# Three units of stored-mask steps open at once at the end of a two-hop graph layer

## The chip, the cores and the metric

The kernel runs on the 8 cores of one Trainium2 chip. The metric is the device time in microseconds of the slowest core. Cores do not talk to each other: each works on one half of the rows and on 64 of the 256 features.

## The reference

A graph layer with attention over a random 0/1 adjacency of 8192 x 8192, cut to what matters:

```python
h = relu(layernorm(x))                                  # 8192 x 256
e = leaky_relu(h @ a[:F] + (h @ a[F:]).T, 0.2)
U = softmax(where(adj > 0, e, -9e15), axis=1)
rowsum = sum(0.5 * U * U, axis=1)
prop = U @ h                                            # first hop
feat = soft_threshold(mix(h, prop - h * rowsum[:, None], coe[2]), 1e-6)
pu = U @ feat                                           # second hop
odd = coe[0] * (feat - coe[3] * pu) + (1 - coe[0]) * h0
out = x + coe[1] * (pu + (feat - coe[3] * pu) * rowsum[:, None]) + (1 - coe[1]) * odd
```

`coe` is the sigmoid of five given numbers. A row without a neighbour would take the mean over all rows, which the kernel carries along as `empty` times a mean.

## The kernel before

The exponential of a leaky ReLU of a sum falls into two products, one for each sign of the sum. So each hop is two masked products: the masks (adjacency and sign) are fp8 tiles that TensorE holds as weights, and the values, scaled by a factor of the column, stream through as fp16 in a high and a low part.

Each core computes the first hop for all 8192 rows in its 64 features, in 12 blocks: 4 blocks of 1024 rows of the other half, then 8 blocks of 512 rows of its own half. A block's adjacency comes in chunks of 128 x 4096 (128 chunks in all). ScalarE and VectorE turn a chunk into two masks, TensorE multiplies. When a block is through, ScalarE copies its sums out of PSUM (`take_sums`), and GpSimd computes from them the block's rows of `feat` and the second hop's values `w2` (`features(b)`, 40 operations, lines 1120 to 1183).

The second hop is wanted for the core's own rows alone. For an own block r, TensorE multiplies the same masks at once with those columns whose `feat` is known by then: all of the other half, and own blocks before r. That is unit n = r, for n from 0 to 7. For own columns that aren't known yet, VectorE packs the masks, one bit each (`pack`), and when the last chunk is through they are unpacked (`unpack(k)`: four VectorE operations from one packed chunk) and multiplied: these are the 36 steps of `STEPS`, each for a pair of row block r and column block rj >= r, 32 matmuls on masks of one of six slots. The steps of row block r are unit n = 8 + r. Before, the order of the steps is written by `BATCHES`: row blocks 0 and 1 together with column blocks 0 to 5, then their column blocks 6 and 7, then row blocks 2 to 7 one after the other. A step with rj = 7 needs `feat` of the last own block, that is the end of `features(11)`. Ahead of the first such step (`F_STEP`, step 12) TensorE also sums `feat` over all rows (line 1066) for the mean; VectorE reduces that (lines 942 and 945).

A unit's products stand in two PSUM banks (`unit_bank`: 4 and 5, or 6 and 7, in turn). ScalarE copies them out in two operations (`take_unit`, line 638), and `combine` makes of them a part of the output: for n < 8 the factors and the row, for n >= 8, the finals, the rows' output, which SP stores. Before, GpSimd does combines 0 to 6 and finals 0 and 1; VectorE does combine 7 and finals 2 to 7. Each final first adds the mean (lines 407 and 409), then the unit's sums (411 to 416). The rows of x and h0 (`add_rows`, three operations, lines 1190 to 1194) are added by GpSimd for r = 0 to 6 ahead of `features(11)`, and inside combine 7 for the last.

Each engine goes through its program in order, with waits on semaphores between them. VectorE's end of the program sets what follows what there: unpack k waits for the steps of unpack k - 6, and a final is put between two unpacks:

```python
for k in range(len(BATCHES)):
    unpack(k)
    if k == closes[0] + 2:
        ...
        combine(dve, GROUPS - 1, "v_comb_chain")
    for r in range(POOL_FINALS, GROUPS):
        if k == closes[r] + UM_SLOTS:
            combine(dve, GROUPS + r, "v_comb_chain")
```

Of the kernel before, what the change touches and what calls it, by code (L numbers as in the profile page):

```python
# [24 lines left out]
ALU = mybir.AluOpType  # L25
ACT = mybir.ActivationFunctionType
AX = mybir.AxisListType

NCORES = 8
P = 128  # L30
N, F = 8192, 256
HALVES, FGROUPS = 2, 4
FO = F // FGROUPS
# [25 lines left out]
PK_SLOTS = 4  # L59
UM_SLOTS = 6  # L60
THIRD = NCH2 + CPB_B + 4
POOL_FINALS = 2


UR, UT = IB_B, IB_B // P
# [6 lines left out]
def known(r, rj):  # L72

    return rj <= r - 1
# [17 lines left out]
HOMES = [("w2", 0), ("um", 0), ("um", 1), ("um", 2), ("um", 3), ("f1row", 0), ("f1row", 1), ("kept", 0), ("kept", 1),  # L92
         ("pk", 0), ("pk", 1), ("h", 0), ("pk", 2), ("pk", 3), ("pk", 0), ("pk", 1), ("h", 1), ("pk", 2), ("pk", 3), ("h", 2)]
STORED = [n for n, home in enumerate(HOMES) if home in HOMES[n + 1:]]
BATCHES = [(r, g) for gs in (range(CPO - 1), range(CPO - 1, CPO)) for r in range(2) for g in gs]
BATCHES += [(r, g) for r, g in sorted(PACKS) if r >= 2]
STEPS = [(k, r, 2 * g + i) for k, (r, g) in enumerate(BATCHES) for i in range(2) if not known(r, 2 * g + i)]
F_STEP = min(d for d, (k, r, rj) in enumerate(STEPS) if rj == GROUPS - 1)

LAST_SLOTS = [(2 * NCH1 - ADJ_SLOTS + i - 14) % ADJ_SLOTS for i in range(ADJ_SLOTS)]  # L100
# [1 line left out]

def steps_to(k):

    return sum(1 for step in STEPS if step[0] <= k)


ALPHA, EPS, THRESH = 0.2, 1e-5, 1e-6
# [96 lines left out]
def build_program():  # L205
# [14 lines left out]
    with es:  # L220
# [128 lines left out]

        def unit_bank(n):  # L350

            return 4 + 2 * (n % 2)

        def hop2_parts(n):

# [6 lines left out]

        def combined(n):

            if n < GROUPS - 1:
                return S["comb_done"], n + 1
            if n == GROUPS - 1:
                return S["v_comb_done"], 1
            r = n - GROUPS
            return (S["final_done"], r + 1) if r < POOL_FINALS else (S["v_final_done"], r - POOL_FINALS + 1)  # L370

        steps_of = {"comb_chain": 0, "v_comb_chain": 0}

        def combine(eng, n, chain):

            part, r = divmod(n, GROUPS)
            sl = slice(OT + r * UT, OT + (r + 1) * UT)  # L380
            so, lo = unit_sums(n)
            ts = slice(0, UT) if chain == "comb_chain" else slice(UT, 2 * UT)
            ta, tb, cu, row = t1[:, ts, :], t2[:, ts, :], d1[:, ts], feat_own[:, r * UT:(r + 1) * UT, :]

            def then(op):
                steps_of[chain] += 1
                op.then_inc(S[chain], 1)
                eng.wait_ge(S[chain], steps_of[chain])

            if part == 0:  # L390

                eng.wait_ge(S["post_done"], OB + r + 1)
                then(eng.tensor_scalar(cu, ki[:, sl], nc3, c1, ALU.mult, ALU.add))
                for factor in (pr, ppr, empty):
                    then(eng.tensor_tensor(factor[:, sl], factor[:, sl], cu, ALU.mult))
                then(eng.tensor_tensor(row, row, spread(ki[:, sl], UT), ALU.mult))
                if r == GROUPS - 1:
                    eng.wait_ge(xh_in[1], 32)
                    then(eng.tensor_scalar(tb, xh_of(r)[1], k0, None, ALU.mult))
                    then(eng.tensor_tensor(row, row, tb, ALU.add))  # L400
                    then(eng.tensor_tensor(row, row, xh_of(r)[0], ALU.add))
            else:

                eng.wait_ge(*combined(r))
                eng.wait_ge(S["rows_done"], min(r + 1, GROUPS - 1))
                eng.wait_ge(S["f_mean_done"], 2)
                then(eng.tensor_tensor(tb, f_mean[:, :].unsqueeze(1).broadcast_to([P, UT, FO]), spread(empty[:, sl], UT),
                                       ALU.mult))
                then(eng.tensor_tensor(row, row, tb, ALU.add))
            eng.wait_ge(S["taken_done"], 2 * (n + 1))  # L410
            then(eng.tensor_tensor(so, so, lo, ALU.add))
            eng.sem_inc(S["added_done"], 1)  # L412
            then(eng.tensor_tensor(ta, so[:, :, 0, :], spread(pr[:, sl], UT), ALU.mult))
            then(eng.tensor_tensor(tb, so[:, :, 1, :], spread(ppr[:, sl], UT), ALU.mult))
            then(eng.tensor_tensor(ta, ta, tb, ALU.add))
            then(eng.tensor_tensor(row if part == 0 else o_sb[:, r, :, :], row, ta, ALU.add))
            eng.sem_inc(combined(n)[0], 1)

# [101 lines left out]
        def _(act):  # L520
# [104 lines left out]
            def take_unit(n):  # L625

                if n < GROUPS:
                    act.wait_ge(S["mm_done"], block_end(OB + n))
                else:
                    act.wait_ge(S["step_done"], steps_to(BATCHES.index((n - GROUPS, CPO - 1))))  # L630
                if n < 2:
                    act.wait_ge(S["post_done"], OB)
                if n >= 1:
                    act.wait_ge(S["added_done"], n)
                if n >= 2:
                    act.wait_ge(*combined(n - 2))
                for to, part, scale in zip(unit_sums(n), hop2_parts(n), (2.0, 2.0 / LO)):
                    act.activation(to, part, ACT.Copy, scale=scale).then_inc(S["taken_done"], 1)  # L638
# [35 lines left out]
        def _(dve):  # L674
# [259 lines left out]
                if own_pair(c) in PACKS:  # L934
                    pack(c, PACKS.index(own_pair(c)))

            closes = [BATCHES.index((r, CPO - 1)) for r in range(GROUPS)]
            for k in range(len(BATCHES)):
                unpack(k)
                if k == closes[0] + 2:  # L940
                    dve.wait_ge(S["f_sum"], 1)
                    dve.reduce_sum(f_mean[:, :], acc[:, 0, :].rearrange("p (t f) -> p f t", f=FO), AX.X)\
                        .then_inc(S["f_sum"], 1)
                    dve.wait_ge(S["f_sum"], 2)
                    dve.tensor_scalar(f_mean[:, :], f_mean[:, :], 1.0 / N, None, ALU.mult).then_inc(S["f_mean_done"], 1)
                    combine(dve, GROUPS - 1, "v_comb_chain")
                for r in range(POOL_FINALS, GROUPS):
                    if k == closes[r] + UM_SLOTS:
                        combine(dve, GROUPS + r, "v_comb_chain")
            for r in range(POOL_FINALS, GROUPS):  # L950
                if closes[r] + UM_SLOTS >= len(BATCHES):
                    combine(dve, GROUPS + r, "v_comb_chain")

        @block.tensor
        def _(pe):
# [103 lines left out]

            for d, (k, r, rj) in enumerate(STEPS):  # L1060
                n = GROUPS + r
                first = rj == r
                if d == F_STEP:

                    pe.wait_ge(S["post_done"], NB)
                    pe.matmul(acc[:, 0, :], ones[:, :], feat_sum[:, :, :].rearrange("p t f -> p (t f)"),
                              start=True, stop=True).then_inc(S["f_sum"], 1)
                if first:
                    pe.wait_ge(S["taken_done"], 2 * (n - 1))
                pe.wait_ge(S["w2_done"], OB + rj + 1)  # L1070
                pe.wait_ge(S["unpack_done"], 4 * (k + 1))
                masks = unpacked[k % UM_SLOTS]
                for jt in range(SJ):
                    for t in range(UT):
                        c0 = rj % 2 * 2 * UR + jt % 2 * UR + t * P
                        m = jt // 2 * 2
                        last = second_hop(n, OT + rj * SJ + jt, t, masks[:, m, c0:c0 + P].bitcast(F8),
                                          masks[:, m + 1, c0:c0 + P].bitcast(F8), first and jt == 0,
                                          rj == GROUPS - 1 and jt == SJ - 1)
                last.then_inc(S["step_done"], 1)  # L1080

        @block.gpsimd
        def _(pool):
# [36 lines left out]
            def features(ib):  # L1120
# [61 lines left out]
                pool.sem_inc(S["w2_done"], 1)  # L1182
                pool.sem_inc(S["post_done"], 1)

            def add_rows(r):

                n = 3 * r
                row, tb = feat_own[:, r * UT:(r + 1) * UT, :], t2[:, 0:UT, :]
                pool.wait_ge(xh_in[r // 4], 32)
                pool.tensor_scalar(tb, xh_of(r)[1], k0, None, ALU.mult).then_inc(S["add_chain"], 1)  # L1190
                pool.wait_ge(S["add_chain"], n + 1)
                pool.tensor_tensor(row, row, tb, ALU.add).then_inc(S["add_chain"], 1)
                pool.wait_ge(S["add_chain"], n + 2)
                pool.tensor_tensor(row, row, xh_of(r)[0], ALU.add).then_inc(S["add_chain"], 1)
                pool.wait_ge(S["add_chain"], n + 3)
                pool.sem_inc(S["rows_done"], 1)

            for b in range(OB):
                features(b)
            for b in range(OB, NB):  # L1200
                if b == NB - 1:
                    for r in range(GROUPS - 1):
                        add_rows(r)
                features(b)
                if b < NB - 1:
                    combine(pool, b - OB, "comb_chain")
            for r in range(POOL_FINALS):
                combine(pool, GROUPS + r, "comb_chain")

    return nc  # L1210

# [41 lines left out]
```

## Time and profile before

| | us |
|---|---|
| median of 3 runs | 1035.79 (1034.77 to 1038.54) |
| the profiled execution's own time | 1036.77 |
| its span, slowest core | 1035.2 |
| spans of the eight cores | 1025.2 to 1035.2 |
| busy: TensorE matmul, VectorE, ScalarE, GpSimd | 818.6, 861.0, 753.8, 506.9 |

A profile holds one execution, with every instruction of each engine. The span runs from the first to the last instruction of a core; the execution's own time is a little longer. Engines are PE (TensorE), DVE (VectorE), ACT (ScalarE), POOL (GpSimd) and SP, a DMA queue; a q behind a name is the engine's sequencer. L12 is line 12 of the kernel. Busy time says how long an engine had an instruction in work, not that the end hung on it.

### The profile page before, as it was taken

The page shows a single profiled execution, that of the slowest core. Times are in us where ns is not written, and L with a number is a line of the kernel's source. Part 1 is how long each engine was busy: PE and PEld are TensorE (multiplying, and loading weights), DVE is VectorE, ACT ScalarE, POOL GpSimd, SP SyncE. Part 2 cuts the span into 40 slices and gives each one's busy share as a digit, 9 for nine tenths or more (in the row PEclk, how much of TensorE's full clock was granted, in tenths as well). Part 3 has the DMA queues.
Part 4 walks back from the last instruction along what each step waited for, and adds up shares of the span by engine and source line. Part 5 has one row for each costly group of instructions (what it writes and reads, how often), then busy time and mean ns, then how long its engine had stood idle before and what let it go on. Part 6 is the DMA issues. An engine that isn't in the chain of part 4 may idle for free.

```text
span 1035.2 us, 31249 instructions; the slowest of 8 cores (1025.2 to 1035.2 us)
## 1 busy us (share of the span) xinstructions
PE 818.6 (79%) x12525; PEld 801.9 (77%) x12525; DVE 861.0 (83%) x1349; ACT 753.8 (73%) x719; POOL 506.9 (49%) x619
## 2 busy tenths in 40 slices
PE   3966577857566666666969898999989999999595
PEld 2866567757566666666959898999989999999485
DVE  6998999888679777977999999797978969796196
ACT  4887899877877787778869897987879597950011
POOL 2440000790087008700875858583838576687530
PEclk9999899988988999898989998998989999999898
DMA  8996299999999999999999999998999989960000
GB/s 289 316 342 210 75 315 343 323 323 341 345 325 335 330 345 313 344 343 328 311 340 302 342 297 317 304 342 300 304 299 287 340 283 343 304 205 3 1 18 27
DMA packets 43431, 288.58 MB, mean 279 GB/s; under 512 B 5078, under 2 KB 6166, under 8 KB 9622
## 3 DMA queue, kind: packets, MB, share of 16 engines
q1 hardware_dynamic: 43286, 286.58, 83.9%
q8 instruction: 99, 1.62, 0.7%
q14 instruction: 46, 0.38, 0.2%
HBM read 284.43 MB, written 2.13 MB: 277 GB/s over the span
## 4 chain that ended last, share of the span: by engine, by line
DVE 25%; DMA 23%; PE 15%; ACT 15%; issue 13%; POOL 8%; DVEq 1%; ACTq 0%; POOLq 0%; SPq 0%
DMA adjb<-adj 23%; ACT edge L555 9%; DVE cmp L789 7%; DVE m L808 5%; DVE m L802 4%; PE acc L1007 4%; PE acc L1009 4%; PE acc L1031 3%; PE acc L1033 3%; ACT cmp L547 2%; DVE h_own L808 1%; DVE h_own L802 1%; POOL t L1190 1%; PE acc L980 1%; DVE um L725 1%
## 5 line engine op out<-in xcount | busy, mean ns | idle before, releaser
L1031 PE MATMUL acc<-w,m 128*128 128x132 f16 x3520 | 462.9, 229 | 154.7 <-DVE m L808 142.3
L555 ACT ACTIVATE edge<-adjb 128x2048 uint8<-128x2048 f32 x248 | 465.7, 1907 | 63.7 <-DMA adjb<-adj 63.2
L1031 PEld LDWEIGHTS acc<-w,m 128*128 128x128 fp8e4 x3520 | 365.1, 104 | 164.3 <-issue 164.1
L1033 PE MATMUL acc<-w,m 128*128 128x132 f16 x3520 | 463.2, 232 | 0.0
L1033 PEld LDWEIGHTS acc<-w,m 128*128 128x128 fp8e4 x3520 | 356.0, 101 | 1.9 <-issue 1.8
L789 DVE TENSOR_SCALAR cmp<-f1row,nodes 128x512 uint8<-128x512 f32 (+1 forms) x512 | 348.5, 721 | 0.3 <-DVE small L821 0.2
L547 ACT ACTIVATE cmp<-f1row,nodes 128x512 uint8<-128x512 f32 (+1 forms) x256 | 197.6, 825 | 63.0 <-DVE m L808 49.0
L802 DVE SCALAR_TENSOR_TENSOR m<-cmp,edge 128x1024 uint32<-128x1024 uint32 x110 | 143.6, 1306 | 97.8 <-ACT edge L555 77.1
L1137 POOL TENSOR_TENSOR sums<-sums,low 128x528 f32<-128x528 f32 (+1 forms) x12 | 21.6, 1799 | 349.3 <-ACT low L623 348.9
L808 DVE SCALAR_TENSOR_TENSOR m<-edge,m 128x1024 uint32<-128x1024 uint32 x110 | 149.3, 1357 | 0.0
L1007 PE MATMUL acc<-w,m 128*128 128x128 f16 x1184 | 136.0, 219 | 1.1 <-DVE m L896 1.1
L1009 PE MATMUL acc<-w,m 128*128 128x128 f16 x1184 | 136.0, 219 | 0.0
L1007 PEld LDWEIGHTS acc<-w,m 128*128 128x128 fp8e4 x1184 | 115.8, 98 | 1.3 <-issue 1.3
L1009 PEld LDWEIGHTS acc<-w,m 128*128 128x128 fp8e4 x1184 | 115.8, 98 | 0.0
L1031 PE MATMUL acc<-w,h_own 128*128 128x132 f16 x576 | 73.4, 225 | 7.8 <-DVE h_own L808 7.8
L1033 PE MATMUL acc<-w,h_own 128*128 128x132 f16 x576 | 73.4, 228 | 0.2
L1031 PEld LDWEIGHTS acc<-w,h_own 128*128 128x128 fp8e4 x576 | 58.5, 102 | 8.6 <-issue 8.6
L638 ACT ACTIVATE sums<-acc 128x512 f32<-128x512 f32 x16 | 9.6, 603 | 75.6 <-DVEq L412 42.1
L1033 PEld LDWEIGHTS acc<-w,h_own 128*128 128x128 fp8e4 x576 | 57.0, 99 | 0.6 <-issue 0.6
L1009 PE MATMUL acc<-w,h_own 128*128 128x128 f16 x448 | 51.6, 219 | 0.0
L1007 PE MATMUL acc<-w,h_own 128*128 128x128 f16 x448 | 51.6, 219 | 0.0
L1007 PEld LDWEIGHTS acc<-w,h_own 128*128 128x128 fp8e4 x448 | 43.8, 98 | 0.0
(224 smaller groups left out, 1205.7 us busy)
## 6 DMA issues: line engine op xcount, KB each, us to landing
adjb<-adj SPq DMA_DIRECT2D x248, 1024.0 KB, 13.3
w<-x SPq DMA_DIRECT2D x7, 1024.0 KB, 17.2
w<-adj SPq DMA_DIRECT2D x4, 1024.0 KB, 19.4
feat_own<-adj SPq DMA_DIRECT2D x2, 1024.0 KB, 25.9
pk<-adj SPq DMA_DIRECT2D x2, 1024.0 KB, 25.4
f1row<-f_scratch SPq DMA_DIRECT2D x4, 512.0 KB, 11.6
f1row<-f_scratch SPq DMA_DIRECT2D x8, 256.0 KB, 11.4
w<-x SPq DMA_DIRECT2D x2, 512.0 KB, 4.7
```

The lines of the kernel that those rows point to most:

```text
L547: act.activation(cmp[:, c % 2, k * rows:(k + 1) * rows], f1row[:, b % 2, 0:rows], ACT.Relu, bias=big[:, j:j + 1], scale=CLASS_SCALE)\
L555: act.activation(edge[:, c % 2, i % 2 * (CH // 2):(i % 2 + 1) * (CH // 2)], half_of(i), ACT.Relu, scale=CLASS_SCALE).then_inc(S["edge_done ...
L725: dve.scalar_tensor_tensor(junk[:, n % JUNK_SLOTS, :], x_tiles(g, t % XG, 1)[:, 0, :], 1.0, a_row[:, k * F:(k + 1) * F], ALU.mult, ALU.mul ...
L789: dve.tensor_scalar(cmp[:, c % 2, k * rows:(k + 1) * rows], f1row[:, b % 2, 0:rows], thr[:, j:j + 1], MASK_BYTE, ALU.is_gt, ALU.mult).then ...
L802: dve.scalar_tensor_tensor(masks1[mask_slot(c)].bitcast(U32), cmp[:, c % 2, :].bitcast(U32), MASK_BITS, edge[:, c % 2, :].bitcast(U32), AL ...
L808: dve.scalar_tensor_tensor(masks2[mask_slot(c)].bitcast(U32), edge[:, c % 2, :].bitcast(U32), MASK_BITS, masks1[mask_slot(c)].bitcast(U32) ...
L980: last = pe.matmul(to[:, k, :], ht[:, u % HT_SLOTS, c0:c0 + P], acol[:, b, :], start=(b == 0), stop=(b == F // P - 1))
L1007: pe.matmul(acc[:, bank, c0:c0 + 2 * FO], mask1, w2[:, j, 0, :], start=(first and t % 2 == 0), stop=False, skip_group_check=True)
L1009: return pe.matmul(acc[:, bank, c0 + 2 * FO:c0 + 4 * FO], mask2, w2[:, j, 1, :], start=False, stop=(final and t % 2 == 1), skip_group_chec ...
L1031: pe.matmul(acc[:, i, 0:2 * W], masks1[mask_slot(c)][:, cs].bitcast(F8), w1[:, j, 0, :], start=first, stop=False, skip_group_check=True)
L1033: last = pe.matmul(acc[:, i, 2 * W:4 * W], masks2[mask_slot(c)][:, cs].bitcast(F8), w1[:, j, 1, :], start=False, stop=final, skip_group_ch ...
L1137: then(pool.tensor_tensor(so, so, low[:, 0:it, :, :], ALU.add))
```

## The change

Three row blocks (`OPEN = 3`) are open at once. The steps of row blocks 0, 1 and 2 with column blocks up to 6 come first (18 steps), then their three steps with column block 7, then the other row blocks as before. Units 8 and on take four pairs of banks in turn, 0 to 3 among them, which the first hop's last block leaves; the feature sum goes to bank 2. GpSimd adds the rows of x and h0 for r = 0 to 3 ahead of `features(11)`, then does combine 7, and then, for all r, adds the mean (`add_mean`) and, for r = 4 to 7, the rows of x and h0. All eight finals are VectorE's, without the mean's two operations, with a wait for the row from GpSimd ahead of their last operation. In `combine` the sum of high and low part comes first.

```diff
-POOL_FINALS = 2
+OPEN = 3
...
-BATCHES = [(r, g) for gs in (range(CPO - 1), range(CPO - 1, CPO)) for r in range(2) for g in gs]
-BATCHES += [(r, g) for r, g in sorted(PACKS) if r >= 2]
+BATCHES = [(r, g) for r, g in sorted(PACKS) if r < OPEN and g < CPO - 1]
+BATCHES += [(r, CPO - 1) for r in range(OPEN)]
+BATCHES += [(r, g) for r, g in sorted(PACKS) if r >= OPEN]
...
+STEPS = [(k, r, rj) for k, r, rj in STEPS if r < OPEN and rj < GROUPS - 1] + \
+        [(k, r, rj) for k, r, rj in STEPS if r < OPEN and rj == GROUPS - 1] + \
+        [(k, r, rj) for k, r, rj in STEPS if r >= OPEN]
...
-            return 4 + 2 * (n % 2)
+            return 4 + 2 * (n % 2) if n < GROUPS else (4, 6, 0, 2)[n % 4]
...
+            eng.wait_ge(S["taken_done"], 2 * (n + 1))
+            then(eng.tensor_tensor(so, so, lo, ALU.add))
+            eng.sem_inc(S["added_done"], 1)
             if part == 0:
...
-                if r == GROUPS - 1:
-                    eng.wait_ge(xh_in[1], 32)
-                    then(eng.tensor_scalar(tb, xh_of(r)[1], k0, None, ALU.mult))
-                    then(eng.tensor_tensor(row, row, tb, ALU.add))
-                    then(eng.tensor_tensor(row, row, xh_of(r)[0], ALU.add))
-            else:
-                eng.wait_ge(*combined(r))
-                eng.wait_ge(S["rows_done"], min(r + 1, GROUPS - 1))
-                eng.wait_ge(S["f_mean_done"], 2)
-                then(eng.tensor_tensor(tb, f_mean[:, :].unsqueeze(1).broadcast_to([P, UT, FO]), spread(empty[:, sl], UT),
-                                       ALU.mult))
-                then(eng.tensor_tensor(row, row, tb, ALU.add))
-            eng.wait_ge(S["taken_done"], 2 * (n + 1))
-            then(eng.tensor_tensor(so, so, lo, ALU.add))
-            eng.sem_inc(S["added_done"], 1)
             then(eng.tensor_tensor(ta, so[:, :, 0, :], spread(pr[:, sl], UT), ALU.mult))
             then(eng.tensor_tensor(tb, so[:, :, 1, :], spread(ppr[:, sl], UT), ALU.mult))
             then(eng.tensor_tensor(ta, ta, tb, ALU.add))
+            if part == 1:
+                eng.wait_ge(S["rows_done"], r + 1)
             then(eng.tensor_tensor(row if part == 0 else o_sb[:, r, :, :], row, ta, ALU.add))
...
-            closes = [BATCHES.index((r, CPO - 1)) for r in range(GROUPS)]
+            placed = 0
             for k in range(len(BATCHES)):
-                unpack(k)
-                if k == closes[0] + 2:
+                if k == OPEN * CPO + 2:
                     dve.wait_ge(S["f_sum"], 1)
-                    dve.reduce_sum(f_mean[:, :], acc[:, 0, :].rearrange("p (t f) -> p f t", f=FO), AX.X)\
+                    dve.reduce_sum(f_mean[:, :], acc[:, 2, :].rearrange("p (t f) -> p f t", f=FO), AX.X)\
                         .then_inc(S["f_sum"], 1)
                     dve.wait_ge(S["f_sum"], 2)
                     dve.tensor_scalar(f_mean[:, :], f_mean[:, :], 1.0 / N, None, ALU.mult).then_inc(S["f_mean_done"], 1)
-                    combine(dve, GROUPS - 1, "v_comb_chain")
...
+                unpack(k)
+                while k >= UM_SLOTS and placed < GROUPS and unit_steps(placed) <= steps_to(k - UM_SLOTS):
+                    combine(dve, GROUPS + placed, "v_comb_chain")
+                    placed += 1
+            for r in range(placed, GROUPS):
+                combine(dve, GROUPS + r, "v_comb_chain")
...
-                if first:
+                if first and r < 2:
                     pe.wait_ge(S["taken_done"], 2 * (n - 1))
+                if first and r == 2:
+                    pe.wait_ge(S["sums_out"], 4 * NB)
+                if first and r == 3:
+                    pe.wait_ge(S["f_sum"], 2)
+                if first and r >= 4:
+                    pe.wait_ge(S["taken_done"], 2 * (n - 3))
...
+            def add_mean(r):
+                row, tb = feat_own[:, r * UT:(r + 1) * UT, :], t2[:, 0:UT, :]
+                pool.wait_ge(S["f_mean_done"], 2)
+                add(pool.tensor_tensor(tb, f_mean[:, :].unsqueeze(1).broadcast_to([P, UT, FO]),
+                                       spread(empty[:, OT + r * UT:OT + (r + 1) * UT], UT), ALU.mult))
+                add(pool.tensor_tensor(row, row, tb, ALU.add))
+                pool.sem_inc(S["rows_done"], 1)
...
                 if b == NB - 1:
-                    for r in range(GROUPS - 1):
+                    for r in range(GROUPS // 2):
                         add_rows(r)
                 features(b)
-                if b < NB - 1:
-                    combine(pool, b - OB, "comb_chain")
-            for r in range(POOL_FINALS):
-                combine(pool, GROUPS + r, "comb_chain")
+                combine(pool, b - OB, "comb_chain")
+            for r in range(GROUPS):
+                if r >= GROUPS // 2:
+                    add_rows(r)
+                add_mean(r)
```

## Rows read from the trace of the kernel before

**Rows 1.** The first line of the page: the span and the spread over the cores.

```profile
span 1035.2 us, 31249 instructions; the slowest of 8 cores (1025.2 to 1035.2 us)
```

**Rows 2.** Core 0 by windows: PE, PEld, DVE, ACT, POOL busy us (instructions), granted clock, DMA.

```profile
950.00:964.00 14.00, 14.00 (x255) 14.00 (x252) 5.55 (x11) 0.00 (x0) 9.83 (x27) 1.00 0.01 2
...
964.00:976.00 12.00, 0.57 (x11) 0.40 (x8) 0.00 (x0) 0.00 (x0) 9.62 (x16) 0.72 0.00 0
...
976.00:978.00 2.00, 1.80 (x2) 0.65 (x3) 0.00 (x0) 0.00 (x0) 0.00 (x0) 0.50 0.00 0
```

**Rows 3.** The waits on core 6 from 930 us on: total, times, longest.

```profile
PE acc L1066 <- POOLq L1183: 11.3, 1, 11.3
```

**Rows 4.** PE's timeline, core 0: start, duration, operation, [idle before, releaser].

```profile
942.97 0.22 PE L1007 MATMUL acc<-w,adjb 128*128 128x128 f16 x1
...
976.20 2.04 PE L1066 MATMUL acc<-feat_sum,ones 128*128 128x512 f32 x2 [11.63 <-POOLq L1183]
...
990.55 0.22 PE L1007 MATMUL acc<-w,m 128*128 128x128 f16 x1 [1.12 <-DVE m L896]
...
1024.43 0.22 PE L1009 MATMUL acc<-w,adjb 128*128 128x128 f16 x1
```

**Rows 5.** POOL's timeline, core 0.

```profile
899.74 0.61 POOL L1163 TENSOR_TENSOR t<-sums,nodes 128x256 f32<-128x256 f32 x1
...
915.86 0.93 POOL L1180 TENSOR_SCALAR w<-t 128x256 f16<-128x256 f32 x1 [0.16 <-POOL t L1179]
...
926.27 1.52 POOL L416 TENSOR_TENSOR feat_own<-feat_own,t 128x256 f32<-128x256 f32 x1
...
941.39 0.92 POOL L1190 TENSOR_SCALAR t<-adjb,small 128x256 f32<-128x256 f32 x1 [0.31 <-POOL feat_own L1194]
...
944.50 1.37 POOL L1190 TENSOR_SCALAR t<-adjb,small 128x256 f32<-128x256 f32 x1 [0.31 <-POOL feat_own L1194]
...
947.93 1.43 POOL L1190 TENSOR_SCALAR t<-adjb,small 128x256 f32<-128x256 f32 x1 [0.31 <-POOL feat_own L1194]
...
951.50 1.38 POOL L1137 TENSOR_TENSOR sums<-sums,low 128x528 f32<-128x528 f32 x1 [0.40 <-POOL feat_own L1194]
...
962.56 0.61 POOL L1163 TENSOR_TENSOR t<-sums,nodes 128x256 f32<-128x256 f32 x1
...
975.03 0.86 POOL L1180 TENSOR_SCALAR w<-t 128x256 f16<-128x256 f32 x1 [0.16 <-POOL t L1179]
...
979.49 0.61 POOL L407 TENSOR_TENSOR t<-f_mean,nodes 128x256 f32<-128x256 f32 x1 [3.61 <-DVE f_mean L945]
...
980.25 0.73 POOL L409 TENSOR_TENSOR feat_own<-feat_own,t 128x256 f32<-128x256 f32 x1
...
985.47 1.33 POOL L411 TENSOR_TENSOR sums<-sums,low 128x512 f32<-128x512 f32 x1 [4.49 <-ACT low L638]
...
996.50 0.73 POOL L416 TENSOR_TENSOR edge<-feat_own,t 128x256 f32<-128x256 f32 x1
```

**Rows 6.** ACT's timeline, core 0: the last part of the last block's sums.

```profile
941.73 0.39 ACT L623 ACTIVATE low<-acc 128x264 f32<-128x264 f32 x1
```

**Rows 7.** DVE's timeline, core 0.

```profile
985.77 1.31 DVE L416 TENSOR_TENSOR feat_own<-feat_own,t 128x256 f32<-128x256 f32 x1
...
987.84 2.56 DVE L896 TENSOR_SCALAR m<-adjb 128x512 uint32<-128x512 uint32 x3
...
998.10 1.08 DVE L896 TENSOR_SCALAR adjb<-adjb 128x512 uint32<-128x512 uint32 x3
...
1021.04 0.69 DVE L411 TENSOR_TENSOR sums<-sums,low 128x512 f32<-128x512 f32 x1 [0.79 <-ACT low L638]
...
1024.35 0.43 DVE L407 TENSOR_TENSOR t<-f_mean,nodes 128x256 f32<-128x256 f32 x1 [0.40 <-DVE edge L416]
...
1025.48 0.69 DVE L411 TENSOR_TENSOR sums<-sums,low 128x512 f32<-128x512 f32 x1 [0.17 <-DVE feat_own L409]
...
1032.39 0.42 DVE L416 TENSOR_TENSOR edge<-feat_own,t 128x256 f32<-128x256 f32 x1
```

More of the change, by code:

```diff
@@ L103, in steps_to, with unit_steps @@
 def steps_to(k):
-    return sum(1 for step in STEPS if step[0] <= k)
+    return max(d + 1 for d, step in enumerate(STEPS) if step[0] == k)
+def unit_steps(r):
+    return STEPS.index((BATCHES.index((r, CPO - 1)), r, GROUPS - 1)) + 1
 ALPHA, EPS, THRESH = 0.2, 1e-5, 1e-6
@@ L363, in combined @@
         def combined(n):
[L365 to L370, printed above, removed]
+            return (S["comb_done"], n + 1) if n < GROUPS else (S["v_final_done"], n - GROUPS + 1)
         steps_of = {"comb_chain": 0, "v_comb_chain": 0}
@@ L629, in take_unit @@
                 else:
-                    act.wait_ge(S["step_done"], steps_to(BATCHES.index((n - GROUPS, CPO - 1))))
+                    act.wait_ge(S["step_done"], unit_steps(n - GROUPS))
                 if n < 2:
@@ L945, in _ @@
                     dve.tensor_scalar(f_mean[:, :], f_mean[:, :], 1.0 / N, None, ALU.mult).then_inc(S["f_mean_done"], 1)
-                    combine(dve, GROUPS - 1, "v_comb_chain")
[L947 to L952, printed above, removed]
+                unpack(k)
[4 more added lines that the diff above has]
+                combine(dve, GROUPS + r, "v_comb_chain")
         @block.tensor
@@ L1065, in _ @@
                     pe.wait_ge(S["post_done"], NB)
-                    pe.matmul(acc[:, 0, :], ones[:, :], feat_sum[:, :, :].rearrange("p t f -> p (t f)"),
+                    pe.matmul(acc[:, 2, :], ones[:, :], feat_sum[:, :, :].rearrange("p t f -> p (t f)"),
                               start=True, stop=True).then_inc(S["f_sum"], 1)
-                if first:
+                if first and r < 2:
                     pe.wait_ge(S["taken_done"], 2 * (n - 1))
+                if first and r == 2:
[4 more added lines that the diff above has]
+                    pe.wait_ge(S["taken_done"], 2 * (n - 3))
                 pe.wait_ge(S["w2_done"], OB + rj + 1)
@@ L1183, in features, with add @@
                 pool.sem_inc(S["post_done"], 1)
+            added = [0]
+            def add(op):
+                added[0] += 1
+                op.then_inc(S["add_chain"], 1)
+                pool.wait_ge(S["add_chain"], added[0])
             def add_rows(r):
-                n = 3 * r
                 row, tb = feat_own[:, r * UT:(r + 1) * UT, :], t2[:, 0:UT, :]
                 pool.wait_ge(xh_in[r // 4], 32)
[L1190 to L1195, printed above, removed]
+                add(pool.tensor_scalar(tb, xh_of(r)[1], k0, None, ALU.mult))
+                add(pool.tensor_tensor(row, row, tb, ALU.add))
+                add(pool.tensor_tensor(row, row, xh_of(r)[0], ALU.add))
+            def add_mean(r):
[3 more added lines that the diff above has]
+                                       spread(empty[:, OT + r * UT:OT + (r + 1) * UT], UT), ALU.mult))
+                add(pool.tensor_tensor(row, row, tb, ALU.add))
                 pool.sem_inc(S["rows_done"], 1)
```

## The prediction

> **What bounds the kernel now.** I read the page first: the slowest core's span is 1035.2 us and the eight cores lie between 1025.2 and that [rows 1]. The change touches what follows the last chunk of the adjacency, so the second view is the one by windows over the last 100 us, where the reader is to see TensorE full at the full granted clock up to 964, then 12 us in which it works 0.57 and VectorE and ScalarE nothing, while GpSimd is busy for 9.62, and a granted clock of 0.50 just after [rows 2]. TensorE's timeline names what ended that: an idle 11.63 us at line 1066, the sum of the features over all rows, released by GpSimd's line 1183, the end of `features` of the last block [rows 4]. The waits of another core show 11.3 us for the same [rows 3], so what is worked out for core 0 goes for all. The timelines of the other engines give the order of time [rows 5 to 7].
>
> TensorE starts stored-mask step 0 at 942.97. From 990.55 the last 19 steps run without a break to a last start at 1024.43 [rows 4]: 607 intervals in 33.88 us, 55.8 ns each, so a step of 32 matmuls takes 1.786 us at the full clock. Twelve steps need nothing of the last block; 942.97 + 12 x 1.786 = 964.4, and the wait begins there. It ends at 976.20 [rows 4], when `features(11)` is through.
>
> GpSimd is late for a reason of its own. The sums of the last block are in SBUF at 941.73 + 0.39 = 942.12 [rows 6], but GpSimd adds rows of x and h0 until it starts `features(11)` at 951.50 and ends it at 975.03 + 0.86 = 975.89, 24.4 us [rows 5]. After TensorE's last matmul (1024.43 + 0.22 = 1024.65) come 10.55 us: finals queued one behind the other on VectorE to 1032.39 + 0.42 = 1032.81 [rows 7], then 2.4 us for the last store.
>
> **The change, part by part.**
>
> *Six more steps ahead of the wait.* With units 0, 1 and 2 open, 18 steps come before the first that needs the last block: 942.97 + 18 x 1.786 = 975.1. Their matmuls are the same as before, in another order. Their masks come from unpacks 0 to 10, which VectorE, idle in that stretch [rows 2], does as the steps free their slots. The full clock is carried over from the stretch before, which is as dense [rows 2].
>
> *`features(11)` earlier.* Only four rows are added ahead of it. The fifth row's first operation is at 941.39 [rows 5], so four are done by then and the sums (942.12) decide: start at about 942.4. With its length kept it ends at 966.8. VectorE now unpacks beside more of it. The bound for that is the block before, beside VectorE's stream of compares: from line 1163 to the last 1180 that one took 899.74 to 916.79, 17.05 us, against 962.56 to 975.89, 13.33 us [rows 5], a ratio of 1.28, so 31.2 us and an end at 973.6. Both ends are ahead of 975.1: the 11.6 us vanish either way, and so does the slow clock. The feature sum took 2.04 us at half the clock [rows 2, 4]; at the full one I take half, 1.0. Step 18 then starts at 976.1 and step 35 would end at 1008.3, against 1024.65: 16.4 us.
>
> *Work moved to GpSimd.* `combine(7)` follows `features(11)`. The same ten operations for unit 6 took from 916.79 to 926.27 + 1.52 = 927.79, 11.0 us [rows 5]; so it ends between 977.8 and 984.6, and I take 977.8, since VectorE has little to do just then. Behind its wait for the mean stand only the additions themselves; the mean is there by 977.4 (its first use was at 979.49, 1.25 us after the feature sum ended). Then GpSimd runs a chain of 28 operations: eight times the mean, two operations from 979.49 to 980.98 [rows 5] and about 0.4 of pause, 1.9 us each, 15.2; and four rows at 3.43 (944.50 to 947.93, VectorE unpacking beside; 3.11 for the row before) [rows 5], 13.7. Together 28.9 us, to 1006.7.
>
> *Work moved to VectorE.* It gets finals 0 and 1, loses `combine(7)`, and each final loses two mean operations: 1024.35 to 1025.48, 1.13 us. What is left of a final is 1021.04 to 1024.35, 3.31 us [rows 7]. The order of its queue from step 19 on is unpack 14, final 0, unpack 15, final 1, unpack 16, final 2, unpacks 17 to 19, finals 3 to 7. Each final waits for its row from GpSimd, and the unpacks behind it wait with it; row 0 is ready at about 979.7, ahead of final 0's last operation, and the later ones need less than the queue.
>
> *What this costs.* Here the trace speaks against the change. While GpSimd had operations in hand, three operations of an unpack took 2.56 us; after its last one ended (996.50 + 0.73 = 997.23) the same three took 1.08 [rows 5, 7]. A `tensor_tensor` of combine 7, of a final's form, that met GpSimd's 985.47 operation took 1.31 where the others take 0.42, and ended 0.28 after GpSimd's (986.80 and 987.08) [rows 5, 7]. So beside a chain on GpSimd VectorE does about one operation for each of GpSimd's.
>
> The Trainium skill says so too ("SBUF — State Buffer", section "Who interferes with whom"): a VectorE instruction with two SBUF inputs, or in a two-port mode, shares a port pair with a GpSimd instruction that reads SBUF, and the second to be issued blocks until the first is done. The trace agrees, with the 0.28 us above. By that rule the finals and unpacks stand behind GpSimd's additions, and the sum is the one that follows here; without it the sum would be the first rival's.
>
> So from 977.9 (step 19's masks free) to 1006.7 VectorE gets through at least 28 operations, and at most 28 + 12 with one more in each of the 12 pauses between rows. I take 35, which is the end of unpack 18. Left are unpack 19 (1.4) and five finals, 5 x 3.31 less the last pause of 0.4: 16.15. End of the finals 1024.3, with the store 1026.7, against 1035.2: 8.5 us. TensorE on the way waits for unpack 17 (operation 31, at about 1003.4, wanted at 999.4), some 4 us, and ends near 1012; that is covered by the finals, which are now the bound.
>
> *Waits at no cost.* Unit 2's first step waits for the sums of the last block (942.1, wanted at 962.6); unit 3's for the reduced sum (by 977.4, wanted at 981.5); units 4 and later for a take four units back. ScalarE's take of unit 9 waits for `combine(7)` and for final 0's first operation, and SP's stores for the finals in their old order; nobody wants either before 997. The cover of all these is the order of steps; if it were gone each would cost TensorE its lateness, and the finals would still end last.
>
> **The rivals.**
>
> *No price for sharing (B).* If VectorE is not held up by additions of this size, TensorE sets the end: 1008.3 + 0.2 and 10.55 less two shorter finals (2.26) is 1016.8, 18.4 us faster. If the unpacks alone are held up, 20 operations at 0.85 in place of 0.36 add some 10 us to VectorE's queue, of which its free time takes about half (an estimate): some 5 us above. For it: in the gaps between GpSimd's operations, and wherever GpSimd is through early, VectorE is free. Against it: the 2.56 and the 1.31 above.
>
> *GpSimd is held up as well (C).* With the ratio 1.28 on its chain, 37.0 us, the end moves by 8.1 to 1034.8: no change. Starting it at 984.6 alone costs 6.8. For it: the block before. Against it: beside unpacks, an operation of the mean took 0.61 to 0.73 and a row 3.43 instead of 3.11, 10% at most.
>
> *GpSimd loses every turn (D), the slower side.* An operation that takes 0.73 at 996.50 took 1.52 at 926.27 [rows 5]. If all 28 did, each with 0.15 behind it and 12 pauses of 0.25 more, the chain is 49.8 us and the end 20.9 later, 1047.6. It turns from gain into loss where the chain passes 28.9 + 8.5 = 37.4 us, 1.34 us an operation, since the rows hold VectorE's queue and with it the last unpacks. It speaks against it that only the stream of long compares made such rows.
>
> That the change doesn't close the gap would need `features(11)` to pass 32.7 us; the bound is 31.2.
>
> **How the numbers follow.** Profiled, the execution took 1036.77 us, 1.6 over its span, and the median of the runs is 1.0 below it; taking 8.5 off the median of 1035.79 gives 1027.3. Chances: the forecast 0.58 (with the pauses' use and the chain's start between 1022 and 1033), B 0.22 (1017.4 to 1022), C 0.15 (1031 to 1036), D 0.05. The range is 1017.4 to 1033.5: it leaves out D, the upper half of C and a little of the forecast's top, some 0.15 to 0.2. A measurement here can tell about 0.5%, 5.2 us, from no change; below 1030.6 lie B and all but 0.03 of the forecast's 0.58, so faster 0.77, same 0.18, slower 0.05.
>
> **What would show it.** In the new profile: no wait at the feature sum's line, TensorE at the full clock through 975, and its matmuls over near 1012 (B: 1008); `features(11)` starting near 942.4 and lasting 25 to 31 us; GpSimd's last mean addition near 1007; unpacks 14 to 18 and finals 0 to 2 with operations of 0.8 to 1.0 us in place of 0.35 to 0.42, and five finals of 3.3 us in a row at the end without a wait for ScalarE. The prediction is wrong if TensorE's end, or a wait of VectorE for rows, ends last; or if the time before 942.97 moves, which nothing in the change should do.

## The result and the profile after

The changed kernel takes 1026.46 us in the median (4 runs, 1024.44 to 1027.50) against 1037.07 for the kernel before on the same chip: a ratio of 0.9898 with a 95% interval of 0.9878 to 0.9918. Timed again later, the ratio was 0.9902 (0.9883 to 0.9920). That is 10.6 us or 1.0% faster, where 8.5 us was forecast; the interval lies clear of 1.

The slowest core is now core 2. Its page line, and TensorE's timeline: the first stored-mask matmul, the feature sum (line 1058 now), the last matmul.

```profile
span 1026.0 us, 31242 instructions; the slowest of 8 cores (1016.1 to 1026.0 us)
...
945.95 0.22 PE L999 MATMUL acc<-w,adjb 128*128 128x128 f16 x1
...
978.11 1.08 PE L1058 MATMUL acc<-feat_sum,ones 128*128 128x512 f32 x2
...
1011.81 0.22 PE L1001 MATMUL acc<-w,adjb 128*128 128x128 f16 x1
```

Against [rows 4] the idle time in front of the feature sum is gone, and the sum takes 1.08 us in place of 2.04. I call the time from the first of these matmuls to the end of the core's span the tail, and from here on I count times from that matmul. The tail is 1025.97 - 945.95 = 80.0 us; before, it was 1035.2 - 942.97 = 92.2 us [rows 1, 4]. All eight cores agree: 91.9 to 92.3 before, 79.9 to 80.0 after. So the tail is 12.2 us shorter. TensorE ends 66.1 us into it in place of 81.7; what follows its last matmul grew from 10.55 to 13.9 us.

The windows of that core (the columns are those of [rows 2]) show where the tail is now full:

```profile
953.00:967.00 14.00, 14.00 (x255) 14.00 (x253) 11.25 (x20) 0.00 (x0) 10.90 (x21) 1.00 0.01 2
967.00:979.00 12.00, 12.00 (x204) 11.45 (x202) 4.04 (x10) 0.00 (x0) 9.46 (x15) 1.00 0.01 3
...
981.00:1009.00 28.00, 27.47 (x493) 27.32 (x491) 24.88 (x42) 5.44 (x10) 22.35 (x28) 1.00 0.05 17
1009.00:1026.00 17.00, 3.03 (x55) 2.86 (x52) 10.57 (x23) 3.26 (x6) 0.00 (x0) 0.73 0.12 39
```

In the first two stretches TensorE has 14.00 of 14 and 12.00 of 12 at a granted clock of 1.00; before, it had 0.57 of 12 in the second at 0.72 [rows 2]. In the third VectorE is busy for 24.88 of 28 and GpSimd for 22.35. In the last TensorE has 3.03 left and VectorE goes on alone.

GpSimd's timeline answers to [rows 5]: the start of the last block's features, their end, combine 7, and the chain of additions with its first and last operations.

```profile
945.23 1.30 POOL L1135 TENSOR_TENSOR sums<-sums,low 128x528 f32<-128x528 f32 x1 [1.20 <-ACT low L617]
...
970.03 0.93 POOL L1178 TENSOR_SCALAR w<-t 128x256 f16<-128x256 f32 x1 [0.16 <-POOL t L1177]
971.32 1.37 POOL L396 TENSOR_TENSOR sums<-sums,low 128x512 f32<-128x512 f32 x1 [0.37 <-POOL w L1178]
...
980.42 0.61 POOL L1202 TENSOR_TENSOR t<-f_mean,nodes 128x256 f32<-128x256 f32 x1 [1.53 <-DVE f_mean L938]
981.18 0.91 POOL L1204 TENSOR_TENSOR feat_own<-feat_own,t 128x256 f32<-128x256 f32 x1
...
1007.19 0.82 POOL L1202 TENSOR_TENSOR t<-f_mean,nodes 128x256 f32<-128x256 f32 x1 [0.20 <-POOL feat_own L1196]
1008.15 0.72 POOL L1204 TENSOR_TENSOR feat_own<-feat_own,t 128x256 f32<-128x256 f32 x1
```

The features start 0.7 us ahead of the tail's first matmul and last 25.7 us; the chain of 28 operations runs from 980.42 to 1008.87, 28.5 us. VectorE's timeline beside it, and behind it (answering to [rows 7]): final 0; three operations of unpack 17; the first operation of final 3, the first two of final 4 and the first of final 5; the last operation of final 7.

```profile
983.38 1.21 DVE L396 TENSOR_TENSOR sums<-sums,low 128x512 f32<-128x512 f32 x1
984.79 0.56 DVE L405 TENSOR_TENSOR t<-sums,nodes 128x256 f32<-128x256 f32 x1 [0.20 <-DVE sums L396]
985.45 0.77 DVE L406 TENSOR_TENSOR t<-sums,nodes 128x256 f32<-128x256 f32 x1
986.32 0.43 DVE L407 TENSOR_TENSOR t<-t 128x256 f32<-128x256 f32 x1
986.92 0.58 DVE L410 TENSOR_TENSOR edge<-feat_own,t 128x256 f32<-128x256 f32 x1 [0.17 <-DVE t L407]
...
1000.75 2.04 DVE L890 TENSOR_SCALAR cmp<-h_own 128x512 uint32<-128x512 uint32 x3
...
1006.32 1.22 DVE L396 TENSOR_TENSOR sums<-sums,low 128x512 f32<-128x512 f32 x1
...
1010.54 0.69 DVE L396 TENSOR_TENSOR sums<-sums,low 128x512 f32<-128x512 f32 x1 [0.27 <-DVE edge L410]
1011.43 0.42 DVE L405 TENSOR_TENSOR t<-sums,nodes 128x256 f32<-128x256 f32 x1 [0.20 <-DVE sums L396]
...
1013.78 0.69 DVE L396 TENSOR_TENSOR sums<-sums,low 128x512 f32<-128x512 f32 x1 [0.26 <-DVE edge L410]
...
1023.14 0.42 DVE L410 TENSOR_TENSOR edge<-feat_own,t 128x256 f32<-128x256 f32 x1 [0.17 <-DVE t L407]
```

Three operations of an unpack take 2.04 us (1.08 alone), and the sum of high and low part 1.21 (0.69 alone). From 1010.54 on GpSimd has nothing left, and a final takes 3.24 us from start to start (1010.54 to 1013.78). Finals 4 to 7 follow final 3 one behind the other, and the last ends at 1023.56. In the waits, TensorE waits for one unpack, 0.5 us in all. No final waits for a row from GpSimd: ahead of their last operation (line 410) all eight wait for VectorE's own operation before it, 0.2 us each.

```profile
PE acc L999 <- DVE cmp L890: 0.5, 1, 0.5
DVE edge L410 <- DVE t L407: 1.4, 8, 0.2
```

### The profile page after: what moved, and what is told of

Its sections match the earlier page's. It is cut to its first block, busy times and chain, and to the rows that moved or that the text cites. A ratio compares the mean times of both kernels' runs of the same rounds, so it can differ in the third digit from the quotient of the medians.

```text
span 1026.0 us, 31242 instructions; the slowest of 8 cores (1016.1 to 1026.0 us)
## 1 busy us (share of the span) xinstructions
PE 819.5 (80%) x12525; PEld 803.8 (78%) x12525; DVE 860.5 (84%) x1334; ACT 754.0 (73%) x719; POOL 515.6 (50%) x634
## 4 chain that ended last, share of the span: by engine, by line
PE 28%; DVE 26%; DMA 21%; ACT 13%; issue 11%; POOL 1%; DVEq 1%; ACTq 0%; SPq 0%; POOLq 0%
DMA adjb<-adj 20%; ACT edge L549 8%; PE acc L1025 7%; PE acc L1001 7%; PE acc L999 7%; PE acc L1023 6%; DVE cmp L783 6%; DVE m L802 5%; DVE m L796 5%; ACT cmp L541 2%; PE acc L972 1%; DVE h_own L796 1%; DVE h_own L802 1%; DVE um L719 1%; POOL nodes L1101 1%
```

## The experiments

Each run's tail is that of all its cores, which agree within 0.2 us unless another spread is given; the time of one run also holds the time ahead of the tail, which scatters by several us from run to run. Where the spread of a time isn't given, it comes from one run.

**No additions after combine 7.** GpSimd leaves out the mean of all rows and the rows of x and h0 for r = 4 to 7.

```diff
-            for r in range(GROUPS):
-                if r >= GROUPS // 2:
-                    add_rows(r)
-                add_mean(r)
+            pool.wait_ge(S["f_mean_done"], 2)
+            for r in range(GROUPS):
+                pool.sem_inc(S["rows_done"], 1)
```

> Tail means the time from TensorE's first stored-mask matmul to the end of the core's span; it is 92.2 us on every core before and 80.0 after. This kernel leaves out the mean for all rows and the rows of x and h0 for r = 4 to 7, so GpSimd does nothing after combine 7. Theory (VectorE's queue is held up operation by operation beside GpSimd's chain): finals 0 to 2 take 3.3 us each and an unpack 1.4, TensorE ends last at 65 to 66 us into the tail, and the tail is 74. Rival Q (VectorE's queue of 64 operations is too long whatever runs beside it): no change of the tail, 79 to 80. Rival R (the finals wait for GpSimd's rows): 74 as well, but without operations of VectorE getting shorter.

Measured: tail 73.9, TensorE's end at 65.4 without a wait. VectorE beside the same steps:

```profile
998.41 1.09 DVE L890 TENSOR_SCALAR cmp<-h_own 128x512 uint32<-128x512 uint32 x3
...
1001.56 0.70 DVE L396 TENSOR_TENSOR sums<-sums,low 128x512 f32<-128x512 f32 x1
...
1005.29 0.69 DVE L396 TENSOR_TENSOR sums<-sums,low 128x512 f32<-128x512 f32 x1 [0.76 <-ACT low L632]
...
1010.65 0.69 DVE L396 TENSOR_TENSOR sums<-sums,low 128x512 f32<-128x512 f32 x1 [2.39 <-ACT low L632]
```

The three unpack operations take 1.09, the sum 0.69, and in front of finals 4 and 5 VectorE waits for ScalarE's copies (0.76 and 2.39 us), that is, for TensorE. So 6.1 us of the 80.0 come from GpSimd's additions. Q falls: the queue's length alone keeps nothing at 80. R isn't excluded by the tail, since the waits for rows are gone too, but the operations did get shorter, and the changed kernel's own waits show none for a row.

**More additions that nobody waits for.**

```diff
+            for _ in range(28):
+                add(pool.tensor_tensor(t1[:, 0:UT, :], t1[:, 0:UT, :], t2[:, 0:UT, :], ALU.add))
```

> 28 additions of 128x256 on GpSimd's own scratch after its last row; nobody waits for them. Theory: finals 3 to 7 now run beside a chain of some 24 us and take 4.3 to 5.0 us each where they took 3.3; the tail grows from 80.0 by 5 to 8 us. Rivals Q and R: nobody waits, so the tail stays at 80.0.

Measured: the last final ends at 83.6 in place of 77.6. (The tail itself, 88.8, is set by GpSimd's own last addition at 88.5, so the finals are what to compare.) One of the finals, and GpSimd's extra additions at that time:

```profile
1025.22 0.87 DVE L396 TENSOR_TENSOR sums<-sums,low 128x512 f32<-128x512 f32 x1 [0.27 <-DVE edge L410]
1026.29 0.67 DVE L405 TENSOR_TENSOR t<-sums,nodes 128x256 f32<-128x256 f32 x1 [0.20 <-DVE sums L396]
1027.06 0.76 DVE L406 TENSOR_TENSOR t<-sums,nodes 128x256 f32<-128x256 f32 x1
1027.92 0.76 DVE L407 TENSOR_TENSOR t<-t 128x256 f32<-128x256 f32 x1
1028.85 0.69 DVE L410 TENSOR_TENSOR edge<-feat_own,t 128x256 f32<-128x256 f32 x1 [0.17 <-DVE t L407]
```

```profile
1021.09 5.58 POOL L1220 TENSOR_TENSOR t<-t 128x256 f32<-128x256 f32 x6
```

A final's operations take 0.67 to 0.87 where they took 0.42 to 0.69, and a final 4.6 us in place of 3.24 (1020.63 to 1025.22). No semaphore ties the two engines here. R falls: it is the operations that get longer; there is no wait.

**Memsets in their place.** 40 of them, which write and don't read.

```diff
+            for _ in range(40):
+                add(pool.memset(t1[:, 0:UT, :], 0.0))
```

> 40 memsets of 128x256 on GpSimd's scratch after its last row, in place of the 28 additions of the earlier run; nobody waits for them, and they write and don't read. If the shared thing is the second read port of SBUF, as the operations with two inputs use it, finals 3 to 7 stay at 3.2 us and the last one ends at 77.6 into the tail. If any GpSimd operation holds VectorE up, they take 4 to 4.6 and the last ends at 81 to 84.

Measured: the last final ends at 77.6, as in the changed kernel (the tail is 80.8, GpSimd's last memset ending at 80.5). A final, and GpSimd at the same time:

```profile
1020.35 0.69 DVE L396 TENSOR_TENSOR sums<-sums,low 128x512 f32<-128x512 f32 x1 [0.27 <-DVE edge L410]
1021.24 0.42 DVE L405 TENSOR_TENSOR t<-sums,nodes 128x256 f32<-128x256 f32 x1 [0.20 <-DVE sums L396]
1021.77 0.42 DVE L406 TENSOR_TENSOR t<-sums,nodes 128x256 f32<-128x256 f32 x1
1022.30 0.42 DVE L407 TENSOR_TENSOR t<-t 128x256 f32<-128x256 f32 x1
1022.90 0.43 DVE L410 TENSOR_TENSOR edge<-feat_own,t 128x256 f32<-128x256 f32 x1 [0.17 <-DVE t L407]
```

```profile
1019.52 4.61 POOL L1220 MEMSET t<- 128x256 f32 x11
```

The operations take 0.69 and 0.42 to 0.43, as they do alone. So GpSimd at work does not by itself hold a final up; its additions do. That they read SBUF is the difference that this run was made for. A memset is also shorter than an addition (some 0.4 us against 0.9 from start to start), which was not tried apart, and no memset ran beside an unpack.

**Two units open instead of three.**

```diff
-OPEN = 3
+OPEN = 2
```

> Two units open instead of three, all else as in the changed kernel: 13 steps ahead of the feature sum in place of 18. The block's features end about 25 us into the tail and the sum is wanted at 23.2. Theory: TensorE waits some 2 us, which the finals cover, and the tail stays within 78 to 82; most of the closed gap came from the rows moved off the front of the last block's features. Rival (the third unit pays for itself, 5 steps at 1.79): the tail grows by 7 to 9 us.

Measured: tail 80.4 to 80.5. TensorE waits, as expected, and the finals cover it:

```profile
PE acc L1058 <- POOLq L1181: 1.6, 1, 1.6
PE acc L999 <- DVE cmp L890: 0.8, 1, 0.8
```

With four rows ahead of the features, the third unit is worth 0.4 us of the 12.2.

**The kernel before with four rows ahead of the features.**

```diff
-                    for r in range(GROUPS - 1):
+                    for r in range(GROUPS // 2):
                         add_rows(r)
...
+            for r in range(GROUPS // 2, GROUPS - 1):
+                add_rows(r)
             for r in range(POOL_FINALS):
```

> The kernel before with one part of the change alone: four rows instead of seven ahead of the last block's features, the other three behind them. Theory: the features end about 25 us into the tail where step 12 is wanted at 21.4, so TensorE's wait falls from 11.6 to 3 to 4 us, and the tail from 92.2 to 82 to 85. Rival (the order of the steps is what pays): the tail stays above 88.

Measured: tail 85.0 to 85.6, at and just above the upper edge of what was expected; the wait at the feature sum is 3.3 us.

```profile
PE acc L1066 <- POOLq L1183: 3.3, 1, 3.3
```

This one edit, three rows moved behind the features, brings 7 of the 12.2 us. From here to the changed kernel with two units open (80.4) it is another 4.8 us, for the one step more ahead of the feature sum, the other banks and the work moved between GpSimd and VectorE; these weren't tried apart, but for the mean in the next run. The new order of the steps with seven rows left ahead of the features was not run.

**The mean on VectorE.** Finals add the mean themselves; GpSimd's chain is the four rows.

```diff
             if part == 1:
                 eng.wait_ge(S["rows_done"], r + 1)
+                eng.wait_ge(S["f_mean_done"], 2)
+                then(eng.tensor_tensor(tb, f_mean[:, :].unsqueeze(1).broadcast_to([P, UT, FO]), spread(empty[:, sl], UT),
+                                       ALU.mult))
+                then(eng.tensor_tensor(row, row, tb, ALU.add))
...
-                add_mean(r)
+                pool.sem_inc(S["rows_done"], 1)
```

> The changed kernel, but each final on VectorE adds the mean itself (two more operations, 1.13 us), and GpSimd only the four rows, 12 operations in place of 28. Theory: VectorE's own work from the sum on is 7 + 8 x 4.37 = 42 us, from 35 to 77, with 2 to 4 us for sharing; with the store the tail is 81 to 84. Rival (sharing costs as much as the work it saves): 80, no change.

Measured: tail 82.6 to 83.8. Sharing is dear, and still GpSimd is the better place for the mean, by 2.6 to 3.8 us.

**Six rows ahead of the features.**

```diff
-                    for r in range(GROUPS // 2):
+                    for r in range(6):
...
-                if r >= GROUPS // 2:
+                if r >= 6:
```

> The changed kernel with six rows in place of four ahead of the last block's features. The features start some 6 us later and end near 31, still ahead of the 32.2 at which TensorE wants them; GpSimd's chain has 22 operations, starts near 39 in place of 34.5 and ends near 61 in place of 62.9. Theory: the tail falls by 1 to 2 us to 78 to 79. Rival Q: no change.

Measured: tail 80.2 to 80.3, no gain; the expectation missed. GpSimd is through at 59.6 in place of 62.9, but its chain starts later, final 1 ends at 49.8 in place of 47.7, and TensorE waits 2.7 us for unpack 17, behind final 2:

```profile
PE acc L999 <- DVE cmp L890: 2.7, 1, 2.7
```

Six operations fewer in the chain did not help here: they left at its end, while the start of VectorE's queue was held back.

**h0 scaled by ScalarE.** ScalarE multiplies h0 by k0 in place, a row is two additions, and seven rows go ahead of the features.

```diff
-                add(pool.tensor_scalar(tb, xh_of(r)[1], k0, None, ALU.mult))
-                add(pool.tensor_tensor(row, row, tb, ALU.add))
+                pool.wait_ge(S["scaled"], r // 4 + 1)
+                add(pool.tensor_tensor(row, row, xh_of(r)[1], ALU.add))
...
-                    for r in range(GROUPS // 2):
+                    for r in range(7):
...
+            act.wait_ge(S["coef_chain"], 9)
+            for i in range(2):
+                act.wait_ge(xh_in[i], 32)
+                act.activation(xh[:, i, 1, :, :], xh[:, i, 1, :, :], ACT.Copy, scale=k0).then_inc(S["scaled"], 1)
             take_sums(NB - 1, 0)
```

> ScalarE, idle at that point, scales the h0 rows by k0 in place (two operations of 128x1024), so a row takes GpSimd two additions in place of three operations, and seven rows fit ahead of the last block's sums. After combine 7 GpSimd has 18 operations left in place of 28. Theory (VectorE pays for each GpSimd operation beside it): GpSimd ends at 51 to 53 us into the tail in place of 62.9, finals 3 to 7 no longer queue, the tail is 74 to 76, the time 4 to 6 us below the changed kernel's. Rival Q: the tail stays at 79 to 80. Rival R (rows are late): no, they are not waited for now; 80.

Measured: tail 76.7 to 76.8, 1023.73 us in the median, a ratio to the kernel before of 0.9876 (0.9854 to 0.9898). GpSimd ends at 51.1 and TensorE at 65.4 without a wait. The direction and GpSimd's end are as expected; the tail is 0.8 above the expected span, as finals 3 to 7 still queue (they end at 61.1, 64.3, 67.6, 70.8 and 74.4). The edit does two things at once, fewer operations for GpSimd and more rows ahead of the features; of these, six rows ahead brought nothing by themselves. With two units open:

> The same with two units open. Theory: with VectorE's queue relieved, the third unit is worth what TensorE waits without it, some 2 us: tail 76 to 78. Rival (the third unit is worth nothing in any case): the same tail as with three, within 0.5.

Measured: tail 76.7 to 77.0, TensorE waiting 1.8 us for the features. The third unit is worth nothing here either; my theory missed and the rival held, since VectorE still ends last.

**The changed kernel and the last one side by side.**

> The changed kernel again, beside the next one on the same chip: a tail of 80.0 on every core, and a time 10 to 13 us below the kernel before.

> ScalarE scaling h0, again: a tail of 76.8 on every core, 3.2 below the changed kernel's; the medians differ by 2 to 4 us. If they differ by nothing, what is left of the tail is hidden in the spread of the time ahead of it.

Measured: tails 80.0 and 76.7 to 76.8; 1027.14 us (6 runs, 1025.90 to 1028.21) and 1023.53 us (5 runs, 1023.29 to 1024.77) against 1037.64, ratios 0.9902 and 0.9870 (0.9848 to 0.9891). The version with ScalarE is faster than both kernels, by 3.6 us than the changed one; 4 to 6 had been expected of it before its first run.

**The kernel before against itself.**

> The kernel before against itself, for the scatter of the time ahead of the tail, since the tails of 92.2 and 80.0 promise 12.2 us and the medians show 10.5. If the change leaves the time ahead of the tail alone, the slowest core of the kernel before begins its tail at the same 943 to 946 us that the changed kernel's runs show (span less 80.0), with a mean of 944 to 945 over the runs. If the change costs something there, the kernel before begins it 1 to 2 us earlier, at 942 to 944.

Measured: 1036.02 against 1036.38, a ratio of 0.9998 (0.9983 to 1.0013). Taking 92.2 from the slowest core's span, the tail of the kernel before starts at 942.4 in the mean of 12 runs. On the chip of the run before this one, where both can be compared, it was 943.6 (11 runs) for the kernel before and 945.5 (6 runs) for the changed one; for the version with ScalarE 945.5, and 945.4 against 943.0 on another chip. So the change costs some 2 us ahead of the tail, and 12.2 less 1.9 is 10.3, where the medians on that chip differ by 10.5.

Where: by VectorE's second masks, in the mean of the eight cores, chunks 80 to 96 took 107.8 and 107.9 us in two profiles of the kernel before and 110.0 and 110.1 in two of the changed one; up to chunk 80 and from 96 to 127 they differ by less than 1. In that stretch the only edited work is GpSimd's `combine`, where the sum of high and low part now comes ahead of the factors. The rows are not the cause: with three of them moved and the old `combine`, the stretch took 108.1, while the other nine profiles with the new `combine` show 109.6 to 110.5. That its order is the cause was not tried alone, and stays open.

## Why the prediction came out as it did

*The gap.* Right in its numbers. The feature sum starts 32.16 us into the tail (forecast 975.1 - 942.97 = 32.1), at the full clock, and takes 1.08 (forecast 1.0). The features start at -0.7 (forecast -0.6) and end at 25.0, between the bounds of 23.8 and 30.6. What closes the gap was not weighed: with the features through at 25, five steps fewer cost 0.4 us, and the rows moved from their front bring 7 us in the kernel before. These two figures don't rank the two parts: the 0.4 was measured with the rows already moved, and the 7 with the old order. In the kernel before the features end 975.89 - 942.97 = 32.9 us into the tail, and 18 steps keep TensorE busy to 32.1; so by this estimate the order alone would have left a wait of about 1 us.

*GpSimd's chain.* Its length is right: 28.5 us (forecast 28.9), from 34.5 to 62.9 into the tail (forecast 34.8 to 63.7). Its start is right partly by luck. The forecast let it follow combine 7, at 966.8 + 11.0; the features ended 1.2 us later than that, combine 7 took 7.6 us (971.32 to 978.89), and the chain waited 1.53 us more for the mean.

*The price of sharing.* Right in kind: the three experiments with no additions, with more of them and with memsets show it, and the case without a price, forecast at 1016.8 - 942.97 = 73.8, came to 73.9 with the additions left out. The Trainium skill's rule ("SBUF — State Buffer", section "Who interferes with whom") says that a VectorE operation with two SBUF inputs contends with a GpSimd operation that reads SBUF and not with one that only writes it; these runs agree, 0.42 to 0.43 beside memsets and 0.67 to 0.76 beside additions of the same size.

*How many operations VectorE gets through beside the chain.* This term was mis-sized. I took 35, with 40 as the most; by 1009.16 VectorE was through 42, 0.67 us each in place of 0.82. The forecast took VectorE to be the one that blocks each time, one operation for each of GpSimd's and a few more in the pauses. That did not hold. The first operation of a row takes GpSimd 0.92 us while VectorE is idle (941.39 in [rows 5]); two of the four in the chain took 1.42 and 1.43, on all eight cores, and three VectorE operations went by each time:

```profile
988.29 1.28 DVE L890 TENSOR_SCALAR m<-pk 128x512 uint32<-128x512 uint32 x3
...
988.40 1.42 POOL L1194 TENSOR_SCALAR t<-adjb,small 128x256 f32<-128x256 f32 x1 [0.32 <-POOL feat_own L1204]
```

The three take 0.41, 0.41 and 0.61 us, and overlap a little at their ends. Whether GpSimd worked more slowly in its 1.42 us or waited in it, no run tells. The kernel before had shown the same beside the operation at 947.93, 1.43 us [rows 5]; the forecast was taken from the 2.56 of another unpack.

```profile
947.82 1.29 DVE L896 TENSOR_SCALAR cmp<-f1row 128x512 uint32<-128x512 uint32 x3
```

So unpack 17 came 0.5 us late for TensorE and not 4, and the finals end at 77.6 where 81.3 was forecast: 3.7 us better.

*The time ahead of the tail.* The prediction put it at nothing, and named a move there as a sign of being wrong. It moved: some 2 us, for the worse. The cause is open, as said above.

*The time.* That 1026.46 lies 0.8 us from the forecast of 1027.3 is partly luck. The tail came out 3.7 us shorter than forecast and the time ahead of it some 2 us longer, which cancel in part. The kernel before also came out 1.3 us above the median that the forecast started from (1037.07 against 1035.79). As a gain it is 10.6 us against 8.5.

*The rivals.* B's mechanism doesn't hold, as the sharing has a price of 6.1 us in the tail. C and D don't set the time either: single operations of GpSimd took longer, as above, but its chain as a whole was as long as forecast, and its mean operations took 0.61 to 0.91.

## What to carry to other kernels

When an engine is late for work that another waits for, look first at what it does ahead of that work: moving three rows behind the features, a small edit, brought 7 us. Ask of every part of a change what it is worth once the others are in: the third open unit was then worth 0.4. Work that was moved to an idle GpSimd was paid for by VectorE, whose operations grew longer beside it, and it still paid here (2.6 to 3.8 us) because VectorE's queue was the end; giving part of it to a third engine with time to spare, here ScalarE, together with more rows ahead of the features, brought another 3.2 us of the tail. Compare stages by their own length on every core: the tails of the eight cores agree within 0.4 us before and 0.1 after, while the time of the kernel before went from 1032.31 to 1039.45 in 17 runs.

## What was not expected of the hardware

A stream of GpSimd memsets left VectorE's two-input operations at their time alone (0.42 to 0.43), while additions of the same size stretched them to 0.67 to 0.76. And it can be GpSimd that is slower: in two of four encounters its multiplication by a number per partition grew from 0.92 to 1.42 and 1.43 us beside a VectorE unpack.
